# A reordered prologue for a two-direction state-space block with routed experts

**Trace summary.** The page is one execution under the profiler, slowest core; times in us unless marked ns, Lnnn a source line. Parts: engine busy times, 40 slices in busy tenths (PEclk is TensorE's granted clock), DMA queues, the critical chain, the costliest instruction groups (busy, mean ns, idle before and its releaser), DMA issues.

```text
span 471.3 us, 10220 instructions
## 1 busy us (share of the span) xinstructions
PE 387.6 (82%) x2890; PEld 345.9 (73%) x2890; DVE 367.4 (78%) x1086; ACT 287.6 (61%) x817; POOL 311.7 (66%) x468
## 2 busy tenths in 40 slices
PE   2875789979799989989899888999963089999991
PEld 1364668868788868778889878899952089999990
DVE  4666667999997989998889988896986248877771
ACT  2425577958579988778777888987620034444430
POOL 3591698456497597858989988689374226555652
PEclk9865598989899999999999999999985579999997
DMA  7300000000000000001010110013011758788740
GB/s 202 86 0 0 13 1 1 2 1 1 1 1 2 2 1 2 0 1 48 0 47 3 47 45 2 0 20 162 27 66 50 232 148 234 226 222 229 217 133 1
DMA packets 21558, 29.18 MB, mean 62 GB/s; under 512 B 4076, under 2 KB 14572, under 8 KB 21376
## 3 DMA queue, kind: packets, MB, share of 16 engines
q1 hardware_dynamic: 17808, 21.24, 16.0%
q0 software_dynamic: 2832, 6.50, 3.8%
q10 hardware_dynamic: 864, 0.80, 0.5%
HBM read 20.97 MB, written 8.01 MB: 62 GB/s over the span
## 4 chain that ended last, share of the span: by engine, by line
PE 29%; DVE 20%; issue 9%; ACT 8%; SPq 5%; DMA 3%; POOL 2%; ACTq 1%; POOLq 0%; DVEq 0%
PE bank L1472 4%; DVE bank L1662 4%; PE bank L1489 3%; PE bank L1277 3%; DMA zs<-routed_rows 2%; PE bank L1293 2%; PE bank L1297 2%; PE bank L1270 2%; PE bank L1289 2%; DVE st L1708 2%; SPq L529 2%; SPq L536 2%; DVE cx L1674 1%; PE bank L1257 1%; DVE xn L1551 1%
## 5 line engine op out<-in xcount | busy, mean ns | idle before, releaser
L631 POOL TENSOR_TENSOR accb<-accb,prod 128x512 f32<-128x512 f32 x48 | 61.1, 1274 | 32.7 <-ACT accb L908 29.1
L1662 DVE SCALAR_TENSOR_TENSOR bank<-raw,cw,bank 128x512 f32<-128x512 f32 x96 | 72.0, 750 | 2.3 <-ACT bank L918 0.9
L833 POOL DMA_INDIRECT out_dram<-raw x39 | 38.1, 976 | 36.8 <-DVE raw L2082 17.5
L1277 PE MATMUL bank<-skip,cx 128*128 128x128 f32 x256 | 42.9, 292 | 10.2 <-DVE st L1708 9.9
L667 POOL TENSOR_SCALAR lseg<-strict,av 128x128 f32<-128x128 f32 x128 | 47.7, 385 | 3.4 <-PE bank L1270 2.4
L1148 ACT ACTIVATE raw<-bank 128x128 f32<-128x128 f32 x39 | 10.8, 277 | 57.0 <-PE bank L1461 51.4
L1277 PEld LDWEIGHTS bank<-skip,cx 128*128 128x128 f32 x256 | 35.5, 200 | 13.1 <-DVE st L1708 12.5
L957 ACT ACTIVATE xt<-bank,dtv 128x128 f32<-128x128 f32 x128 | 39.3, 360 | 7.0 <-PE bank L1258 6.8
L1489 PE MATMUL bank<-raw 128*128 x312 | 43.1, 281 | 0.0
L1472 PE MATMUL bank<-raw,zs 128*128 128x128 f32 x312 | 42.8, 282 | 0.0
L749 POOL DMA_INDIRECT routed_rows<-rows,rowat x32 | 32.6, 1018 | 15.4 <-issue 8.2
(11 more groups left out here) (231 smaller groups left out, 1106.8 us busy)
## 6 DMA issues: line engine op xcount, KB each, us to landing
zs<-in_w_dram SPq DMA_DIRECT2D x39, 258.0 KB, 3.4
zs<-routed_rows SPq DMA_DIRECT2D x39, 130.0 KB, 3.5
xs<-in_u_dram SPq DMA_DIRECT2D x4, 512.0 KB, 5.3
raw<-in_w_dram SPq DMA_DIRECT2D x1, 2048.0 KB, 8.2
routed_rows<-padrow ACTq DMA_DIRECT2D x6, 130.0 KB, 3.9
out_dram<-raw POOLq DMA_INDIRECT x39
routed_rows<-rows,rowat POOLq DMA_INDIRECT x32, 2.6
yzb<-in_wmod_dram SPq DMA_DIRECT2D x1, 384.0 KB, 4.3
```

The source lines that it names most:

```text
L631: pool.tensor_tensor(accb[:, :], accb[:, :], prod[:, :], ALU.add).then_inc(s_tapb, 1)
L833: pool.indirect_dma_start(out_rows, bass.IndirectOffsetOnAxis(ap=tok[:, s % 4, :].bitcast(mybir.dt.uint32), axis=0), ob[:, s % 4, :], None ...
L1277: last = pe.matmul(bank[4 + Q % 2][:, h * HD:(h + 1) * HD], cx[:, S % 2, h, c0:c0 + P], skip[:, d * NH + h, :], start=(h == 0), stop=False ...
L1662: dve.scalar_tensor_tensor(out=bank[1][:, :], in0=raw[:, g, c0:c0 + BLK], scalar=cw[:, d, g, k:k + 1], in1=bank[1][:, :], op0=ALU.mult, op ...
```

**Old kernel.**

| what | value |
|---|---|
| median of three runs | 475.38 us (472.0 to 475.88) |
| profiled execution: its own time | 473.19 us |
| profiled execution: its span | 471.3 us |
| TensorE busy, share of the span | 387.6 us, 82% |
| VectorE busy | 367.4 us, 78% |
| GpSimd busy | 311.7 us, 66% |
| ScalarE busy | 287.6 us, 61% |
| mean granted TensorE clock | 0.913 of full speed |

**Reference program.**

```python
mod = (silu(c) @ wmod).reshape(2, 6, 1, 128)
sa, ca, ga, sb, cb, gb = (mod[:, i] for i in range(6))
h = layernorm(x) * (1 + ca) + sa
zxbcdt = h @ in_proj_w.T                  # z 256, x and B, C 384, dt 2 columns
# for the forward and the reversed sequence, each with its own parameters:
dt = softplus(zxbcdt[..., -2:] + dt_bias)
A = -exp(A_log)
xBC = silu(conv4(xBC) + conv_b)
# scan over tokens: state = state * exp(dt * A) + dt * x * B;  y = state * C + D * x
yz = y * silu(z)
branch = yz * rsqrt(mean(yz * yz) + eps) * norm_w
x = x + ga * ((y_fw + reversed(y_bw)) @ out_proj_w.T)
h = layernorm(x) * (1 + cb) + sb
x = x + gb * ffn(h)                       # each token goes to the best of 8 experts
```

**Modification.** The prologue is reordered on all engines. Weights and small inputs are loaded by ScalarE's DMA queue, and the first 512 tokens needed have a load of their own. Normalisation tiles are doubled, so two blocks can be in work. The three later turned blocks go to banks of their own, and the step sizes of each block follow its modulation, all in bank 4. The table `pick`, and the tables of A, are made on ScalarE. Softplus follows the step sizes; the second x projection, modulation rows and z are put behind it. Several zero fills move ahead of the first statistics.

```diff
 def side_order():
-    for A in (0, 1):
-        yield ("xT", A)
-    for g in (2, 0, 1):
-        yield ("raw", 0, g)
-    yield ("xT", 2)
-    for g in (2, 0, 1):
-        yield ("raw", 1, g)
-    yield ("xT", 3)
-    yield ("dt", 0)
-    for m in (0, 1):
-        yield ("z", 0, m)
-    yield ("pfx", 0)
-    yield ("erow", 0)
+    for key in (("xT", 0), ("raw", 0, 2), ("raw", 0, 0), ("raw", 0, 1), ("raw", 1, 2), ("raw", 1, 0),
+                ("raw", 1, 1), ("z", 0, 0), ("z", 0, 1)):
+        yield key
...
+OTHER = (0, 1, 2, 2, 3, 5, 4, 4)   # banks of ("yT", last, 1), ("o", last, 0), ("o", last, 1),
+                                   # ("xT", 1), ("xT", 2), ("xT", 3), ("pfx", 0), ("erow", 0)
...
-        xn = sb("xn", [P, BT, DM])
+        xn = sb("xn", [P, 2, BT, DM])     # also stat, mv, ve, rstd
...
+        def acc(S, g):
+            return bank[5] if (S, g) == (0, 1) else bank[1]
...
 # SyncE
-            load_x(1)
+            q = TPB - BT
+            sp_.dma_start(xs[:, q:TPB, :], u_rows[:, q:TPB, :]).then_inc(s_x[1], 16)
             sp_.dma_start(wm[:, :], wmod).then_inc(s_mod, 16)
+            sp_.dma_start(xs[:, h:q, :], u_rows[:, h:q, :]).then_inc(s_xmid, 16)
             load_x(0)
-            sp_.dma_start(wx[:, :], w_xbc).then_inc(s_win, 16)
-            sp_.dma_start(wz[:, :], w_zdt).then_inc(s_win, 16)
-            for dst, src in (...):                    # nine small inputs
-                sp_.dma_start(dst, src).then_inc(s_small, 16)
...
 # GpSimd
+            link(pool.tensor_tensor(ident3[:, :], ident[0:3 * W, 0:W], ident[0:3 * W, W:2 * W], ALU.add))
+            link(pool.tensor_tensor(ident3[:, :], ident3[:, :], ident[0:3 * W, 2 * W:3 * W], ALU.add))
...
-            reciprocal_deviation(0)                   # 1, 2 and 3 between constants and pick
+            for A in range(NBLK):
+                reciprocal_deviation(A)
...
-            for c in range(3):
-                pv = pick[c * W:(c + 1) * W, :, :].rearrange("k t (h n) -> k t h n", h=NH)
-                for h in range(NH):
-                    last = pool.affine_select(out=pv[:, :, h, :], ...)
...
 # ScalarE
+            # dma_start of wx, wz (s_win) and cw, cb (s_conv)
+            act.wait_ge(s_ct, 16)
             act.activation(csil[:, :], ct_in[:, :], ACT.Silu).then_inc(s_csil, 1)
+            # dma_start of the seven other small inputs (s_small)
+            act.wait_ge(s_const, 4)
+            act.activation(pick[:, :, :].rearrange("k t (h n) -> k t h n", h=NH),
+                           ident3[:, :].rearrange("k (h t) -> k t h", h=NH).unsqueeze(3)
+                           .broadcast_to([3 * W, TPB, NH, NS]), ACT.Copy).then_inc(s_pick, 1)
...
+            modulate(0)
             act.wait_ge(s_small, NSMALL)
-            act.activation(ab[:, :, 0], alog[:, :], ACT.Exp).then_inc(s_ab, 1)
-            modulate(0)
-            modulate(1)
+            act.activation(aneg[:, :], alog[:, :], ACT.Exp).then_inc(s_neg, 1)
+            act.wait_ge(s_neg, 1)
+            act.activation(aneg[:, :], aneg[:, :], ACT.Copy, scale=-1.0).then_inc(s_neg, 1)
+            keep_raw(0, 2)
+            act.wait_ge(s_conv, 32)
             act.wait_ge(s_scaled, 1)
-            keep_raw(0, 2)
             tap0_bc(0)
             keep_raw(0, 0)
             tap0_x(0, 0)
-            keep_raw(0, 1)
+            modulate(1)
+            for k in range(2 * NH):
+                last = act.activation(ab[:, k, :], ones[:, 0:TPB], ACT.Copy, scale=aneg[:, k:k + 1])
             modulate(2)
-            for g in (2, 0, 1):
-                keep_raw(1, g)
             modulate(3)
-            # row from banks 2 and 3
-            tanh_z(0, 0)
-            tanh_z(0, 1)
             tanh_x(0, 0)
             softplus_exp(0)
             softplus_log(0)
+            keep_raw(0, 1)
             tap0_x(0, 1)
+            keep_raw(1, 2)
             tanh_bc(0)
-            tanh_x(0, 1)
+            # row from banks 2 and 3
             decay_tables(0)
+            tanh_x(0, 1)
             keep_b(0)
             start_rows_out(0)
             c_over_b(0)
+            keep_raw(1, 0)
+            keep_raw(1, 1)
+            tanh_z(0, 0)
             tap0_bc(1)
             tap0_x(1, 0)
             tokens_major(0)
             decays(0)
+            tanh_z(0, 1)
...
 # TensorE
-            def step_sizes(b):  ...                   # all 16 chunks
+            def first_step_sizes(i):
+                wait_free(pe, USE["xT", i])
+                for t in range((NBLK - 1 - i) * BT, (NBLK - i) * BT):
+                    last = pe.matmul(bank[4][:, NDT * t:NDT * (t + 1)], hT[:, t // BT, (t % BT) * P:(t % BT + 1) * P],
+                                     wz[:, DI:ZW], start=True, stop=True)
+                last.then_inc(s_dt0, 1)
...
             turn(0)
-            # modulation rows into banks 2 and 3
-            turn(1)
-            pe.wait_ge(s_win, 32)
-            for g in (2, 0, 1):
-                project(0, g)
-            turn(2)
-            for g in (2, 0, 1):
-                project(1, g)
-            turn(3)
-            step_sizes(0)
-            for m in range(2):
-                project_z(0, m)
+            pe.wait_ge(s_win, 32)
+            project(0, 2)
+            project(0, 0)
+            turn(1)
+            first_step_sizes(0)
+            turn(2)
+            first_step_sizes(1)
+            turn(3)
+            first_step_sizes(2)
+            first_step_sizes(3)
+            project(0, 1)
+            # modulation rows into banks 2 and 3
+            project(1, 2)
             sums(0)
+            project(1, 0)
             start_rows(0)
+            project(1, 1)
+            project_z(0, 0)
             prepare(0)
+            project_z(0, 1)
...
 # VectorE
-            fill0(dve.memset(pick[:, :, :], 0.0))
+            # memset of bb, bs, st and padrow ahead of the first statistics
...
             stats(0)
             # modc
-            normed(0)
             stats(1)
+            normed(0)
+            stats(2)
             normed(1)
             # cb and cw times 0.5
-            stats(2)
+            stats(3)
             normed(2)
-            # memset of bs, bb, st
-            stats(3)
             normed(3)
-            # tables of A
             taps_x(0, 0)
-            softplus_arg(0)
-            gate_z(0, 0)
-            gate_z(0, 1)
+            first_softplus_arg()                      # softplus_arg(0) with bank 4 and s_dt0
             gate_x(0, 0)
             softplus_one(0)
+            # skip
             softplus_end(0)
             taps_x(0, 1)
             gate_bc(0)
+            decay_copies(0)
             gate_x(0, 1)
-            decay_copies(0)
-            # gb_sum, skip, padrow
             cut_starts(0)
             cut_rest(0)
+            gate_z(0, 0)
             # gb_sum, won
             mix(0)
+            gate_z(0, 1)
```

More of the change, by code:

```diff
@@ L162 @@
 LATE = 1000
-for _bank, _key in enumerate((("yT", B * NBLK - 1, 1), ("o", B * NBLK - 1, 0), ("o", B * NBLK - 1, 1))):
+OTHER = (0, 1, 2, 2, 3, 5, 4, 4)
+for _bank, _key in enumerate((("yT", B * NBLK - 1, 1), ("o", B * NBLK - 1, 0), ("o", B * NBLK - 1, 1),
+                              ("xT", 1), ("xT", 2), ("xT", 3), ("pfx", 0), ("erow", 0))):
     USE[_key] = LATE + _bank
@@ L228, in build @@
         csil_bc = YZB[:, 8 * DM:10 * DM].rearrange("p (b c) -> p b c", b=B)
[L231 to L234, removed]
-        xn = sb("xn", [P, BT, DM])
+        stat = sb("stat", [P, 2, BT, 6])
+        mv = sb("mv", [P, 2, BT, 2])
+        ve = sb("ve", [P, 2, BT])
+        rstd = sb("rstd", [P, 2, BT])
+        xn = sb("xn", [P, 2, BT, DM])
         hT = sb("hT", [P, NBLK, BLK])
@@ L274, in build @@
         yT = sb("yT", [P, BT, DI])
-        h2c = xn
+        h2c = xn[:, 0]
         rows = sb("rows", [P, RB * BT, ROW])
@@ L304, in build @@
         s_csil = sem("s_csil")
+        s_pick = sem("s_pick")
         s_ab = sem("s_ab")
+        s_neg = sem("s_neg")
+        s_ct = sem("s_ct")
+        s_xmid = sem("s_xmid")
+        s_conv = sem("s_conv")
         s_csbc = sem("s_csbc")
@@ L316, in build @@
         s_free = [sem(f"s_free{k}") for k in range(2)]
-        s_lfull = [sem(f"s_lfull{k}") for k in range(3)]
-        s_lfree = [sem(f"s_lfree{k}") for k in range(3)]
+        s_lfull = [sem(f"s_lfull{k}") for k in range(len(OTHER))]
+        s_lfree = [sem(f"s_lfree{k}") for k in range(len(OTHER))]
         s_st = sem("s_st")
@@ L326, in build @@
         s_zt = sem("s_zt")
+        s_dt0 = sem("s_dt0")
         s_dve = sem("s_dve")
@@ L481, in build @@
         LASTG = B * NBLK - 1
-        NFILL0 = 7
-        NCONST = 18
+        NFILL0 = 6
+        NCONST = 17
         ACT_PADS, SP_PADS = range(0, 6), range(6, NE)
@@ L559, in _ @@
                 load_w1(s, first)
-        NSMALL = 9 * 16
+        NSMALL = 7 * 16
         @block.gpsimd
@@ L580, in _ @@
                                     pattern=[[-1, P]], channel_multiplier=1))
-            hold(pool, s_fill0, 4)
```

(133 more changed lines are left out.)

48 lines of the change are left out of this document (19 added, 29 removed).

**Estimate beforehand.** The prediction took the prologue, one chain across the engines until the first mixing, as the bound: exponents 18 us earlier, less 3 us at the sums and 2 us at the first chunk, net 13 us, so 462 us, range 455 to 468.

**Outcome.** Run time went down by 3.6%.

The changed kernel takes 458.55 us (median of four, 454.71 to 461.37) where the kernel before takes 475.63 (median of four, 472.00 to 478.64): ratio 0.9639, 95% interval 0.9541 to 0.9736, which is 12 to 22 us.

The account below looks back on a forecast made before the run.

Parts of the forecast that it names:

- The prologue sets the time: Until the first mixing at 54.66 us the kernel is one chain across the engines; shortening it should shorten the whole time.
- From argument to the decay exponents: Softplus argument to decay exponents: 9.1 us with z and x gating inside, about 5 us without z, gaining 4 us.
- the step sizes of three blocks go into gaps between the turns: TensorE prologue: only about 1.7 of 6.96 us of step sizes stays behind the last modulation; last ones at about 21 us.
- The give-back of 5 us: Between exponents and first mixing: sums delayed by some 3 us and the first chunk's preparation by 2 us more.
- the modulation rows and two x projections delay the sums by 3 us at half clock: On TensorE between step sizes and sums: this work takes about 9 us at half clock, delaying the sums some 3 us.
- one z half delay the first chunk by 2: One z half (about 1.9 of 3.76 us) ahead of the first chunk's preparation, behind ScalarE's copies: 2 us more.
- the 9 us at half clock: Modulation rows (3.18 us at full clock) with two x projections on TensorE, at the old prologue's half clock from 30 us on.
- 15 us at the argument: Softplus argument 15 us earlier than its old start at 35.92, with the last step sizes at about 21 us.
- 4 behind it: From argument to exponents, z moved out: a gain of 4 us more, exponents near 27 us against 45.

**Why the prediction held in its sum, and where its steps missed.**

The prologue sets the time, as predicted: the lead of 12.91 us at the first mixing is 13.52 at the last of the 64 chunks, and the whole kernel gained 17 us in the medians (12 to 22 by the interval) and 11.9 us between the two profiled executions. The forecast was 13 us. The profiled execution of the changed kernel is the slowest of its four; where the further 4 us of the medians lie is not shown.

**Main cause.** The old front held back the softplus argument, the step for which VectorE needs all step sizes. With four of its features put back into the changed kernel (single tiles, the table `pick` on GpSimd, zero fills between normalisations, all step sizes behind the fourth modulation) the argument started at 35.08 us in place of 25.40, the first mixing at 51.38 in place of 41.75, and the kernel took 468.02 us. So 9.63 of the 12.91 us come from there. The new loads and banks and the tables of A on ScalarE stayed in that kernel; together with all else that was not put back they are worth 0.84 us at the argument (35.08 against 35.92). Single tiles with the old order of statistics gave 24.90 for the argument, so the doubled tiles, in the order that came with them, gained nothing there. With `pick` on GpSimd as well it was 28.12: 3.2 us. The fills and the common wait added 7.0 us, of which 4.8 lie between the start of the last normalisation and the argument, where the wait acts, and 2.1 ahead of it, where the fills stand (0.3 of these were there before the fills, at the third block's normalisation). The two were not run apart.

**The rest, 3.28 us at the first mixing, is what else the change did**, above all z behind softplus. From argument to the decay exponents (step size times A) about 5 us were forecast where 9.1 had passed; 5.36 was measured. With z put back in front it was 8.84 us, and the way from argument to first mixing grew from 16.35 to 18.68, by 2.33; TensorE's lower rate in part of that run may hold some of this. That about 5 us remain without z was right.

**The step that failed first: the step sizes of three blocks go into gaps between the turns, so the last are done at about 21 us.** The last were done at 25.26. There were no gaps: from 16.1 us until behind the last step sizes TensorE was busy without a break, at 0.21 us a step-size matmul. In one lot behind the turns they gave the argument at 23.88 us, earlier by 1.52, about what a higher rate of TensorE saved in that run (1.7 us). What gained was that the lot no longer waited for all four modulations (the 4.8 us above); the place between the turns gave nothing that can be seen. The 4 us by which the term was too early come from this busy TensorE and from the first normalisation. How they divide is not shown. The first normalisation was not earlier at all: 9.90 us against 9.52, because the second block's statistics stood ahead of it on VectorE, behind the wait for the modulation weights. With single tiles and the old order it started at 8.45.

**A cause that was left out: `pick` on GpSimd.** The change took it to ScalarE, and the prediction gave that no price, though the trace before had four normalisations at 2.76 us beside the selections and 1.11 to 1.30 elsewhere. Of each such four, two lasted 1.1 to 1.2 us, as long as a selection, and two 0.33. With `pick` back on GpSimd the four took 2.75 and 2.77 us again, and the argument came 3.2 us later. The Trainium skill, page "SBUF — State Buffer", section "SBUF: two separate sides", says that GpSimd and those VectorE operations that run in a two-port mode or read two inputs from SBUF share one pair of ports as a lock, which the one that starts first keeps for its whole instruction. This case agrees, as far as durations can tell: the slow normalisations last as long as a selection.

**The give-back of 5 us was too large.** The forecast had the modulation rows and two x projections delay the sums by 3 us at half clock, and one z half delay the first chunk by 2. The sums (the matmuls that add up the exponents) started at 30.91, 0.15 us behind the exponents: the modulation rows took 2.81 us, TensorE reached its full rate near 29 us (an x projection took 2.05 us at 25.13 and 1.02 at 29.62), and everything ahead of the sums was done. The 3.18 us of these rows in the kernel before, taken for full clock because the column read 1.00, were not: with z put back in front the same four matmuls took 1.88 us, beside x projections of 1.0 to 1.1, so the 9 us at half clock were worked out from too long a time. From exponents to first mixing the loss was 1.33 us. A slip of addition helped too: 15 us at the argument and 4 behind it make 19, where 18 was written. So exponents 3.8 us later than forecast (30.76 against 27) and a give-back 3.7 us smaller cancelled, and the first mixing fell where the sum had put it. That the two misses are of one size is luck.

**What TensorE's rate gives is open in part.** Up to the argument the step sizes ran at 0.21 to 0.22 us a matmul in both kernels, so the rate gained nothing there. With idle TensorE filled in the kernel before, the sums ran at full rate, and the first mixing stayed at 54.68 us and the time at a ratio of 0.9983 (0.9922 to 1.0043). In that run the rate had fallen again ahead of the first chunk, whose four decay matmuls took 1.06 us as before; at the 0.61 of the changed kernel the first mixing, which waits for them, would have come some 0.5 us earlier, an estimate from these durations. In the changed kernel they are done at 39.26 and ScalarE takes up their result only at 41.07, behind its other work, so there the first mixing did not wait for them. Between first and third mixing the changed kernel gained a further 2.2 us, 6.23 in place of 8.44, with TensorE at its full rate there; that this comes from the rate is argued from the same durations, not shown by a run.

**What to carry to other kernels.**

Find which mark the start of the main loop waits for, and put back or take away one feature at a time to see which moves that mark: here a common wait for four blocks and a table made on the engine whose work slowed VectorE counted, while doubled buffers, with the order that came with them, gained nothing at that mark once the other waits were gone. A slow run of identical instructions on VectorE (2.76 us where the same four take 1.1) is read together with what GpSimd does at that time. Where executions differ by 1%, marks inside the trace tell effects of 1 to 4 us apart that whole times cannot, but a mark is only comparable if the engine's rate up to it was the same.

**What the runs showed of the hardware that was not expected.**

In these traces TensorE's rate is not always what the granted clock of a stretch says, and it is not fixed by the program. Step sizes of one block in the changed kernel, and in the kernel with z in front:

```profile
16.94 1.71 PE L1202 MATMUL bank<-wz,hT 128*128 128x2 f32 x8
```

```profile
16.18 0.95 PE L1202 MATMUL bank<-wz,hT 128*128 128x2 f32 x8
```

The granted clock from 10 to 20 us reads 1.00 in the first and 0.97 in the second, yet the same eight matmuls take nearly twice as long in the first. The durations fit the two levels, 1.2 and 2.4 GHz, and the column does not tell them apart this early. The Trainium skill, page "TensorE: Matmul & The Clock Gate", section "Seeing it yourself", warns that the clock events in a trace have been seen to be unreliable; this case agrees, so durations of like instructions are the better witness.

Starting the same DMAs took ScalarE longer than it had taken SyncE. Seven small loads in the changed kernel (ACTq is ScalarE's queue), the first, the longest and the last, and what ScalarE did next:

```profile
2.99 0.33 ACTq L851 DMA_DIRECT2D alog<-in_a_log_dram  x1
...
3.93 0.80 ACTq L851 DMA_DIRECT2D dsk<-in_d_skip_dram  x1
...
6.86 0.52 ACTq L851 DMA_DIRECT2D gbias<-in_gate_b_dram  x1
7.42 1.91 ACT L853 ACTIVATE pick<-ident 96x2048 bf16<-96x2048 f32 x1 [3.16 <-issue]
```

They take 4.39 us from first to last, 0.33 to 0.80 each, and ScalarE's next operation, `pick`, starts only behind the last of them (the one activation in between stands ahead of them in its program); on SyncE before the change each took 0.43. It cost nothing here, since the first turned block reached ScalarE only at 11.62 us.
